# Two PSUM banks for distances and two for sums, in place of three and one, in a deformable-convolution kernel

## The chip, the cores and the metric

One core of one Trainium2 chip. The metric is the device time of one execution in microseconds (us); it is taken as the median of several runs.

## The reference

The input x has shape (8, 32, 64, 64). Two residual blocks follow one another.

- `x = x + L0(group_norm(x))`, where L0 is a bidirectional LSTM along the rows with a linear layer behind it.
- `x = x + L1(group_norm(x))`, where L1 is a convolution block with three branches: a plain 3x3 convolution and two deformable line convolutions, one along each axis. The branches are joined by a 1x1 convolution, normalised, and put through a relu.

The change touches the deformable branches only:

```python
h = relu(batchnorm(depthwise3x3(x)))
off = conv1x1(h)                             # 9 offsets for each pixel
ix = wb + off                                # sampling positions along the axis
s = grid_sample_zeros(x, ix, iy)             # linear interpolation, zeros outside
out = einsum('bchwk,ock->bohw', s, weight)   # 9 taps, 32 channels in, 32 out
```

Along one axis the interpolation weight between a sampling position p and a pixel n is max(0, 1 - |p - n|), the "hat" of their distance. So the sampled sum is a product of a matrix of hats with the pixels, which have been multiplied by the tap weights beforehand.

## The kernel before, in words

The kernel is written engine by engine: each engine has its own instruction stream with its own loops, and they meet at semaphores. The last stage, from about 537 us to 980 us of the span, is the two deformable branches (a = 0 and 1). Its work comes in 64 slots: 2 axes, 16 chunks of 8 image rows each, and 2 halves (`par`) of a chunk. The loops turn every two slots.

In one slot TensorE (PE) does these things, in this order, written out in `slot`:

- `project` (line 931): the pixels of the slot ahead times the tap weights, 64 matmuls into PSUM banks 3 to 6. ScalarE (ACT) copies the first of these banks to SBUF (line 476), VectorE (DVE) the other three (line 706).
- ten "uses" u0 to u9 of the distance banks, for the slot ahead. Nine are `dist` (line 918): 8 matmuls that put p - n into one bank. The fifth, u4, is `project_last` (line 943): 32 matmul passes for the ninth tap. After each use except the first and the last come some groups of `product` (line 964) of the current slot, which multiply its hats with its projected pixels and add all of it up in one bank, the sums. Their numbers behind u0 to u9 are (0, 3, 3, 2, 1, 3, 3, 3, 2, 0) of 20 groups. A group has 4 matmuls, and each appears as two passes in the trace.

ACT takes the projected bank first and then the uses in their order: line 487 turns a bank of distances into absolute values in SBUF, line 481 copies u4. Each read adds one to the semaphore `d_read`. DVE clips the absolute values into hats (line 700), and after its seventh hat of a slot it adds the sums of the slot before onto the result (`gather`, line 720), which adds one to `out_read`; in the second branch a statistics step (line 726) follows each gather. GpSimd (POOL) stages the offsets and pixels one slot ahead (lines 341 and 343).

Before a use, PE waits in `free_bank` until ACT has read what the bank held last. With `USES` at 10, the wait ahead of use u is `d_read >= 10 * slot + USE_FREE[u]`. Before the first group of products PE waits for `out_read`, since there is one bank of sums.

```python
USE_BANK = (0, 1, 2, 0, 1, 2, 0, 1, 2, 1)
USE_FREE = (-3, 0, -1, 1, 2, 3, 4, 5, 6, 8)
Y_BANK, O_BANK = (3, 4, 5, 6), 7
```

So u2 to u8 wait for the read of the use three before them, and u9 for the read of u7, two before it. u0 and u1 wait for reads of the slot before (of u6 and u9).

Of the kernel before, what the change touches and what calls it, by code (L numbers as in the profile page):

```python
# [16 lines left out]
C = 32  # L17
# [17 lines left out]
HROWS = ROWS // 2  # L35
SL = HROWS * S
# [12 lines left out]
def build(nc, x, wx, whh, wlin, gate_bias, gate_ind, cw, fus, dsc, pw, dm, vec, avg, sel, pos, out):  # L49
# [5 lines left out]
    with ctx:  # L55
# [25 lines left out]
        ps = [psum[:, i * CH:(i + 1) * CH] for i in range(8)]  # L81
# [111 lines left out]
        def hat_tile(par, i):  # L193
            return v8[:, par, :, :] if i == 8 else vt[:, par, i // 2, 2 * (i % 2):2 * (i % 2) + 2, :]
# [2 lines left out]


        USES, Y8_USE = 10, 4
        USE_BANK = (0, 1, 2, 0, 1, 2, 0, 1, 2, 1)  # L200
        USE_FREE = (-3, 0, -1, 1, 2, 3, 4, 5, 6, 8)
        def hat_use(i):
            return i if i < Y8_USE else i + 1
        Y_BANK, O_BANK = (3, 4, 5, 6), 7
        NORM_BANK = 7
        DW_AHEAD = 3
        DVE_CH = 6
# [153 lines left out]
        def _(act):  # L361
# [111 lines left out]
            with act.Fori(0, 2 * NCH) as g:  # L473
                for par in range(2):
# [3 lines left out]
                    for u in range(USES):  # L478
                        if u == Y8_USE:
                            act.wait_ge(y8_ready, g * 2 + (par + 1))  # L480
                            nc.scalar.activation(y8[:, par, :, :, :],
                                                 ps[USE_BANK[u]].rearrange("p (r q m) -> p r q m", r=HROWS, q=Q),
                                                 ACT.Copy).then_inc(d_read, 1)
                        else:
                            i = u if u < Y8_USE else u - 1
                            act.wait_ge(d_ready, g * (2 * HATS) + (par * HATS + i + 1))
                            nc.scalar.activation(hat_tile(par, i), ps[USE_BANK[u]].rearrange("p (q n) -> p q n", q=2),  # L487
                                                 ACT.Abs).then_inc(d_read, 1)
# [9 lines left out]
        def _(dve):  # L498
# [40 lines left out]
            def stats_of(src, b, lo=0, hi=NCH // 2):  # L539

                for r in range(lo, hi):
                    n = b * (NCH // 2) + r
                    last = nc.vector.bn_stats(stats[:, n, :], src(b, r))
                return last
# [10 lines left out]
            for n in range(4):  # L555
                dve.wait_ge(x_in[n], 16 * Q)
                last = stats_of(flat(xs), n // 2, (n % 2) * 4, (n % 2) * 4 + 4)
# [135 lines left out]
            def hats(r, g, par, between=None):  # L693

                for i in range(HATS):
                    if i in (0, 1, 3):
                        evac_y(r, g, par, (0, 1, 3).index(i) + 1)
                    v = hat_tile(par, i)
                    dve.wait_ge(d_read, r * (2 * USES) + (g * 2 * USES + par * USES + hat_use(i) + 1))
                    nc.vector.tensor_scalar(v, v, 1.0, 1.0, ALU.min, ALU.subtract).then_inc(v_ready, 1)  # L700
                    if i == 6 and between is not None:
                        gather(*between)
# [6 lines left out]
            def sums_of(a, b, r, par):  # L709

                r4 = ds(r * ROWS + HROWS * par, HROWS)
                return accv[:, b, r4, :] if a == 0 else accv[:, b, :, r4].rearrange("p h w -> p w h")

            def gather(a, b, r, par, count, before=None):

                dve.wait_ge(out_ready, count)
                if before is not None:
                    dve.wait_ge(out_read, count + 1)
                v = sums_of(a, b, r, par)
                nc.vector.tensor_tensor(v, ps[O_BANK][:, 0:SL].rearrange("p (r n) -> p r n", r=HROWS), v,  # L720
                                        ALU.add).then_inc(out_read, 1)
                if before is not None:
                    slot_stats(*before)

            def slot_stats(b, r, par):
                return nc.vector.bn_stats(stats_y[:, ds(r * 2 + (b * NCH + par), 1), :].rearrange("p o s -> p (o s)"),
                                          sums_of(1, b, r, par))

            dve.wait_ge(part3, NCH // 2 + 4)
            for a in range(2):  # L730
                for b in range(2):
# [14 lines left out]
                    with dve.Fori(1, 8) as r:  # L746
                        chunk(r, r - 1, True)
            gather(1, 1, 7, 1, 2 * 2 * NCH, (1, 7, 0))
            dve.wait_ge(out_read, 2 + 2 * 2 * NCH)

# [3 lines left out]
            for c in range(8):  # L754
                v = ds(c * (L // 8), L // 8)
# [5 lines left out]
        def _(pe):  # L761
            mm = nc.tensor.matmul
# [110 lines left out]
            for a in range(2):  # L873
                for b in range(2):
# [8 lines left out]
                    for n in range(8):  # L883
# [7 lines left out]
                        last = mm(ps[n][0:NROW, :], pws[:, a, :], rhs, start=True, stop=True)  # L891
                        if n % 2 == 1:
                            last.then_inc(off_mm, 1)
                    for m, (ready, ready_v, done) in enumerate(((part1, part1_v, rest1), (part2, part2_v, rest2))):
                        for n in range(8):
                            if n % 2 == 0:
                                part_wait(ready, ready_v, a, b, n // 2)
                            last = mm(ps[n][0:NROW, :], dmask[:, m, :],
                                      ob[a][0:ONE_ROW + 1, b * PIX + n * CH:b * PIX + (n + 1) * CH],
                                      start=False, stop=True, skip_group_check=True)  # L900
# [5 lines left out]
            def free_bank(s, slots, u):  # L906

                if not (isinstance(s, int) and (s + slots) * USES + USE_FREE[u] <= 0):
                    pe.wait_ge(d_read, s * USES + (slots * USES + USE_FREE[u]))

            def dist(s, slots, par, i):

                free_bank(s, slots, hat_use(i))
                bank = ps[USE_BANK[hat_use(i)]]
                for e in range(2):
# [20 lines left out]
            def project_last(a, s, slots, par):  # L936

                free_bank(s, slots, Y8_USE)
                for r in range(HROWS):
                    x_r = xc[:, par, r * S:(r + 1) * S]  # L940
                    for j, c in enumerate(COLUMN_TILES):
                        half = slice((j % 2) * C, (j % 2) * C + C)
                        last = mm(ps[USE_BANK[Y8_USE]][c, r * P:(r + 1) * P], x_r[:, half], wm8[:, a, j // 2],  # L943
                                  start=(r == 0), stop=(r == HROWS - 1))
                last.then_inc(y8_ready, 1)

            GROUPS = HROWS * 5
            GROUPS_AFTER = (0, 3, 3, 2, 1, 3, 3, 3, 2, 0)

            def product(s, slots, par, group):  # L950
                k, r = group // HROWS, group % HROWS
                if group == 0:
                    pe.wait_ge(y_read_a, s + (slots + 1))
                    pe.wait_ge(y_read_v, s * (Q - 1) + (slots + 1) * (Q - 1))
                    pe.wait_ge(out_read, s + (slots + 2))
                if r == 0:
                    pe.wait_ge(v_ready, s * HATS + (slots * HATS + min(2 * k + 2, HATS)))
                    if k == 4:
                        pe.wait_ge(d_read, s * USES + (slots * USES + Y8_USE + 1))
                cols = slice(r * S, (r + 1) * S)  # L960
                for q in range(Q):
                    w, v = ((y8[:, par, r, q, :], v8[:, par, q // 2, cols]) if k == 4 else
                            (yt[:, par, q, r, k * C:(k + 1) * C], vt[:, par, k, q, cols]))
                    last = mm(ps[O_BANK][C * q:C * q + C, cols], w, v, start=(group == 0), stop=(group == GROUPS - 1))  # L964
                if group == GROUPS - 1:
                    last.then_inc(out_ready, 1)

            def slot(a, s, slots, par, ahead):

                nslots = 0 if slots is None else slots + 1  # L970
                if ahead:
                    pe.wait_ge(xc_ready, s + (nslots + 1))
                    pe.wait_ge(oc_ready, s + (nslots + 1))
                    project(a, s, nslots, 1 - par)
                for u in range(USES):
                    if ahead and u == Y8_USE:
                        project_last(a, s, nslots, 1 - par)
                    elif ahead:
                        dist(s, nslots, 1 - par, u if u < Y8_USE else u - 1)
                    if slots is not None:  # L980
                        g0 = sum(GROUPS_AFTER[:u])
                        for group in range(g0, g0 + GROUPS_AFTER[u]):
                            product(s, slots, par, group)
# [121 lines left out]
```

## Time and profile before

| What | Value |
|---|---|
| Median of 3 runs | 1018.79 us (1007.47 to 1020.22) |
| The profiled execution's own time | 1020.22 us |
| Its span, first to last instruction | 1018.0 us |
| Mean granted TensorE clock | 0.922 of full speed |
| PE busy | 827.3 us, 81% of the span |
| DVE busy | 743.4 us, 73% |
| ACT busy | 586.7 us, 58% |
| POOL busy | 288.6 us, 28% |

These shares are means over stages with different limits. Only the last stage, some 440 us long, holds the lines that are changed, so it has to be read from stretches of that stage.

### The profile page before, as it was taken

What the parts mean: (1) busy time and instruction counts of PE and PEld (TensorE: products, weight loads), DVE (VectorE), ACT (ScalarE), POOL (GpSimd) and SP (SyncE); (2) the same over time, 40 slices, a digit from 0 to 9 for tenths busy, and PEclk for the clock granted to TensorE, in tenths of its full rate; (3) what the DMA queues carried; (4) which work ended last, traced back from release to release, by engine and by line L of the source; (5) the groups of instructions that cost most, each with busy time, mean ns of one, the idle gap of its engine ahead of it and who ended that gap; (6) DMA issues with size and microseconds to landing.
All of it is one profiled execution on the core that took longest, in us unless ns stands there. A gap on an engine that the chain in (4) does not pass through costs nothing.

```text
span 1018.0 us, 55968 instructions
## 1 busy us (share of the span) xinstructions
PE 827.3 (81%) x24204; PEld 592.1 (58%) x24204; DVE 743.4 (73%) x1481; ACT 586.7 (58%) x1133; POOL 288.6 (28%) x307
## 2 busy tenths in 40 slices
PE   0788888888693369876997999999987999999980
PEld 0455555544341124332225888888876888888870
DVE  4566666645999960583446899999986899999975
ACT  0444444401321246655545788888876888888863
POOL 1121211200199998895001101111010111111103
PEclk9999999956796679887899999999999999999995
DMA  7200000000000000000000000000000000000005
GB/s 195 63 2 1 1 0 0 1 1 1 2 0 0 0 0 0 1 1 1 1 0 4 1 0 0 0 0 0 0 2 5 1 0 0 0 0 0 0 2 165
DMA packets 3876, 11.42 MB, mean 11 GB/s; under 512 B 1235, under 2 KB 1759, under 8 KB 3289
## 3 DMA queue, kind: packets, MB, share of 16 engines
q1 hardware_dynamic: 1698, 4.87, 1.7%
q10 hardware_dynamic: 1369, 3.86, 1.4%
q0 software_dynamic: 768, 2.10, 0.7%
q8 instruction: 31, 0.51, 0.2%
q14 instruction: 10, 0.08, 0.0%
HBM read 6.63 MB, written 4.19 MB: 11 GB/s over the span
## 4 chain that ended last, share of the span: by engine, by line
PE 58%; POOL 19%; DVE 9%; issue 6%; ACT 4%; DMA 2%; POOLq 0%; ACTq 0%; DVEq 0%
POOL wide L323 18%; PE psum L964 14%; PE psum L918 14%; PE psum L931 8%; PE psum L943 6%; PE psum L799 5%; PE psum L891 4%; PE psum L786 3%; DVE wide L586 2%; PE psum L841 2%; DVE wide L589 2%; DMA xs<-in_x_dram 2%; ACT wide L388 1%; ACT wide L392 1%; PE psum L854 1%
## 5 line engine op out<-in xcount | busy, mean ns | idle before, releaser
L487 ACT ACTIVATE wide<-psum 128x512 f32<-128x512 f32 x576 | 304.3, 607 | 11.7 <-PE psum L918 11.6
L700 DVE TENSOR_SCALAR wide<-wide 128x512 f32<-128x512 f32 x576 | 251.1, 454 | 45.2 <-ACT wide L487 34.0
L918 PE MATMUL psum<-wide,sels 110*32 110x256 bf16 x4608 | 220.4, 275 | 3.6 <-issue 2.5
L323 POOL TENSOR_TENSOR wide<-wide,offs 128x512 f32 x80 | 180.4, 2255 | 91.3 <-ACT offs L439 75.7
L964 PE MATMUL psum<-wide 128*32 128x64 f32 x8192 | 195.1, 219 | 10.1 <-issue 8.6
L854 PE MATMUL psum<-img,offs 128*128 x288 | 139.5, 647 | 50.5 <-ACT seq L444 44.6
L964 PEld LDWEIGHTS psum<-wide 128*32 128x32 f32 x8192 | 169.9, 109 | 12.7 <-issue 11.4
L341 POOL COPY wide<-offs 110x256 bf16 (+1 forms) x64 | 26.0, 407 | 414.5 <-PE psum L918 381.4
L706 DVE COPY wide<-psum 128x512 f32<-128x512 f32 x192 | 131.0, 682 | 6.2 <-PE psum L931 5.1
L854 PEld LDWEIGHTS psum<-img,offs 128*128 128x128 f32 x288 | 59.2, 208 | 129.3 <-issue 129.3
L657 DVE SCALAR_TENSOR_TENSOR wide<-img,vecs,wide 128x4096 f32<-128x4096 f32 (+1 forms) x24 | 118.1, 4968 | 0.3
L799 PEld LDWEIGHTS psum<-wide 128*64 128x64 f32 x2048 | 75.9, 140 | 66.1 <-issue 65.4
L439 ACT ACTIVATE offs<-img,vecs 128x512 f32 x80 | 56.6, 720 | 98.9 <-POOL wide L323 98.9
L918 PEld LDWEIGHTS psum<-wide,sels 110*32 110x32 bf16 x4608 | 95.7, 97 | 24.3 <-issue 14.3
L799 PE MATMUL psum<-wide 128*64 128x64 f32 x2048 | 89.7, 229 | 21.4 <-DVE wide L597 19.1
L931 PE MATMUL psum<-wc,wide 32*64 32x128 f32 x4096 | 78.5, 280 | 16.4 <-issue 13.2
L392 ACT ACTIVATE wide<-wide 128x64 f32<-128x64 f32 x128 | 32.8, 256 | 91.7 <-DVE wide L589 91.7
L786 PE MATMUL psum<-wide 128*64 128x256 f32 x512 | 81.8, 386 | 0.5 <-issue 0.5
L931 PEld LDWEIGHTS psum<-wc,wide 32*64 32x64 f32 x4096 | 62.7, 131 | 32.7 <-issue 32.7
L943 PE MATMUL psum<-wide 128*32 128x128 f32 x2048 | 68.1, 273 | 1.6 <-issue 1.6
L476 ACT ACTIVATE wide<-psum 128x512 f32<-128x512 f32 x64 | 38.3, 598 | 49.2 <-PE psum L931 49.2
L597 DVE SCALAR_TENSOR_TENSOR wide<-wide 128x64 f32<-128x64 f32 x128 | 32.2, 252 | 42.4 <-ACT wide L392 42.4
(97 smaller groups left out, 900.5 us busy)
## 6 DMA issues: line engine op xcount, KB each, us to landing
xs<-in_x_dram ACTq DMA_DIRECT2D x8, 256.0 KB, 11.1
xs<-in_x_dram SPq DMA_DIRECT2D x8, 256.0 KB, 9.9
out_dram<-wide SPq DMA_DIRECT2D x16, 128.0 KB, 3.7
out_dram<-wide POOLq DMA_DIRECT2D x16, 128.0 KB, 4.2
offs<-in_cw_dram ACTq DMA_DIRECT2D x1, 576.0 KB
sels<-in_sel_dram ACTq DMA_DIRECT2D x1, 495.0 KB
wide<-in_dsc_dram ACTq DMA_DIRECT2D x1, 288.0 KB
wide<-in_wx_dram SPq DMA_DIRECT2D x1, 256.0 KB
```

The lines of the kernel that those rows point to most:

```text
L323: nc.gpsimd.tensor_tensor(h, h, dwp[:, t - 1], ALU.add).then_inc(dwp_used, 1)
L487: nc.scalar.activation(hat_tile(par, i), ps[USE_BANK[u]].rearrange("p (q n) -> p q n", q=2), ACT.Abs).then_inc(d_read, 1)
L657: ins = nc.vector.scalar_tensor_tensor(dst, src, w, dst, ALU.mult, ALU.add)
L700: nc.vector.tensor_scalar(v, v, 1.0, 1.0, ALU.min, ALU.subtract).then_inc(v_ready, 1)
L706: nc.vector.tensor_copy(yt[:, par, q, :, :], ps[Y_BANK[q]].rearrange("p (r m) -> p r m", r=HROWS)).then_inc(y_read_v, 1)
L786: last = mm(bank[DQ * d:DQ * d + DQ, (g % 2) * GROUP * S:(g % 2 + 1) * GROUP * S], wx_s[:, d, g, :], xst[:, par, d, :, b * S:(b + 1) * S], ...
L799: last = mm(gates[half, g], whh_s[:, g, half], hst[:, (j - 1) % UNROLL, b * S:(b + 1) * S], start=False, stop=True, skip_group_check=True)
L854: last = mm(ps[par], cwf[:, t, :], pad_rows(b, it * (2 * ROWS) + ROWS * par, t // 3, t % 3, ROWS), start=(t == 0), stop=(t == 8))
L918: last = mm(bank[c, e * SL:(e + 1) * SL], sels[:, k, c], oc[0:NROW, par, :], start=(e == 0), stop=(e == 1))
L931: last = mm(ps[Y_BANK[q]][S * e:S * e + S, r * P:(r + 1) * P], xc[c, par, r * S:(r + 1) * S], wcv[c, a, e:8:2, :], start=(r == 0), stop=(r ...
L943: last = mm(ps[USE_BANK[Y8_USE]][c, r * P:(r + 1) * P], x_r[:, half], wm8[:, a, j // 2], start=(r == 0), stop=(r == HROWS - 1))
L964: last = mm(ps[O_BANK][C * q:C * q + C, cols], w, v, start=(group == 0), stop=(group == GROUPS - 1))
```

## The change

Distances use banks 0 and 1 in turn, and bank 2 becomes a second bank of sums beside bank 7, one for each half of a chunk. The wait ahead of use u becomes a wait for the read of the use two before it, for every u. The wait ahead of the first group of products no longer asks for the gather of the slot before, but for that of the slot before that one. No instruction that computes is added or taken away.

```diff
         USES, Y8_USE = 10, 4
-        USE_BANK = (0, 1, 2, 0, 1, 2, 0, 1, 2, 1)
-        USE_FREE = (-3, 0, -1, 1, 2, 3, 4, 5, 6, 8)
+        USE_BANK = (0, 1) * 5
+        USE_FREE = tuple(range(-1, 9))
         def hat_use(i):
             return i if i < Y8_USE else i + 1
-        Y_BANK, O_BANK = (3, 4, 5, 6), 7
+        Y_BANK, O_BANK = (3, 4, 5, 6), (2, 7)
...
-                nc.vector.tensor_tensor(v, ps[O_BANK][:, 0:SL].rearrange("p (r n) -> p r n", r=HROWS), v,
+                nc.vector.tensor_tensor(v, ps[O_BANK[par]][:, 0:SL].rearrange("p (r n) -> p r n", r=HROWS), v,
                                         ALU.add).then_inc(out_read, 1)
...
-                    pe.wait_ge(out_read, s + (slots + 2))
+                    pe.wait_ge(out_read, s + (slots + 1))
...
-                    last = mm(ps[O_BANK][C * q:C * q + C, cols], w, v, start=(group == 0), stop=(group == GROUPS - 1))
+                    last = mm(ps[O_BANK[par]][C * q:C * q + C, cols], w, v, start=(group == 0), stop=(group == GROUPS - 1))
```

## Rows read from the trace of the kernel before

**Rows 1.** Waits, 566 to 750 us: who waited for whom, total us, times, longest

```profile
ACT wide L476 <- PE psum L931: 18.8, 27, 0.9
...
PEld psum L931 <- issue: 11.7, 27, 0.7
```

**Rows 2.** Stretches: length, each engine's busy us (instructions), granted clock, DMA

```profile
539.00:541.00 2.00, 2.00 (x43) 1.09 (x44) 1.42 (x3) 1.95 (x4) 0.00 (x0) 0.56 0.03 8
...
566.00:579.45 13.45, 13.07 (x672) 11.95 (x664) 12.19 (x27) 11.46 (x23) 1.49 (x4) 1.00 0.00 0
...
760.00:800.00 40.00, 30.37 (x1432) 26.46 (x1428) 27.85 (x59) 25.15 (x48) 5.30 (x10) 1.00 0.01 3
```

**Rows 3.** Timeline of one slot, PE: start us, us, line, shapes, count

```profile
625.05 0.62 PE L918 MATMUL psum<-wide,sels 110*32 110x256 bf16 x16
...
625.50 0.51 PE L964 MATMUL psum<-wide 128*32 128x64 f32 x24
...
625.83 0.39 PE L918 MATMUL psum<-wide,sels 110*32 110x256 bf16 x8
...
626.39 0.40 PE L918 MATMUL psum<-wide,sels 110*32 110x256 bf16 x8
...
626.83 1.05 PE L943 MATMUL psum<-wide 128*32 128x128 f32 x32
...
627.82 0.40 PE L918 MATMUL psum<-wide,sels 110*32 110x256 bf16 x8
...
628.38 0.40 PE L918 MATMUL psum<-wide,sels 110*32 110x256 bf16 x8
...
628.93 0.40 PE L918 MATMUL psum<-wide,sels 110*32 110x256 bf16 x8
...
629.49 0.40 PE L918 MATMUL psum<-wide,sels 110*32 110x256 bf16 x8
...
630.08 0.40 PE L918 MATMUL psum<-wide,sels 110*32 110x256 bf16 x8
...
630.87 1.20 PE L931 MATMUL psum<-wc,wide 32*64 32x128 f32 x64 [0.39 <-issue]
...
632.00 0.62 PE L918 MATMUL psum<-wide,sels 110*32 110x256 bf16 x16
```

**Rows 4.** Timeline of the same slot, ACT; the last row from a narrower window

```profile
625.11 0.60 ACT L476 ACTIVATE wide<-psum 128x512 f32<-128x512 f32 x1 [0.48 <-PE psum L931]
...
625.60 2.06 ACT L487 ACTIVATE wide<-psum 128x512 f32<-128x512 f32 x4
...
627.96 0.60 ACT L481 ACTIVATE y<-psum 128x512 f32<-128x512 f32 x1 [0.30 <-PE psum L943]
...
628.45 2.68 ACT L487 ACTIVATE wide<-psum 128x512 f32<-128x512 f32 x5
...
629.40 1.13 ACT L487 ACTIVATE wide<-psum 128x512 f32<-128x512 f32 x2
```

**Rows 5.** Timeline of the stage's first slot, which has no products: PE, PEld, ACT

```profile
538.97 1.93 PE L918 MATMUL psum<-wide,sels 110*32 110x256 bf16 x32
...
540.78 0.81 PEld L943 LDWEIGHTS psum<-wide 128*32 128x32 f32 x32 [0.35 <-ACT wide L487]
...
542.58 0.12 PEld L918 LDWEIGHTS psum<-wide,sels 110*32 110x32 bf16 x8 [0.56 <-ACT y L481]
...
544.05 0.12 PEld L918 LDWEIGHTS psum<-wide,sels 110*32 110x32 bf16 x8 [0.86 <-ACT wide L487]
...
541.93 0.60 ACT L481 ACTIVATE y<-psum 128x512 f32<-128x512 f32 x1 [0.22 <-PE psum L943]
...
544.51 0.60 ACT L487 ACTIVATE wide<-psum 128x512 f32<-128x512 f32 x1
```

**Rows 6.** Timeline of a slot in the second branch: gather, and the next products

```profile
811.30 0.72 DVE L720 TENSOR_TENSOR seq<-psum,seq 128x256 f32 x1
...
812.90 0.51 PE L964 MATMUL psum<-wide 128*32 128x64 f32 x24
```

## Prediction

> **What bounds the kernel now.** Only the last stage contains changed lines, so I read that stage and leave the averages over the whole kernel alone. I began with the list of waits for a stretch of ordinary slots. It has seven kinds of wait in it, and in none does TensorE wait for a semaphore of ScalarE or VectorE: ScalarE waits for TensorE's projections, and TensorE's own gaps ahead of a projection are put down to issue [rows 1]. Next the stretches: over two slots, 13.45 us, TensorE is busy 13.07 us at full clock, VectorE 12.19 and ScalarE 11.46 [rows 2]. So TensorE sets the pace, and ScalarE is not far behind: whatever makes TensorE stand still is paid in full unless TensorE would have stood still later in the same slot anyway. Last the timeline of one slot, engine by engine, because the change moves waits between these two engines, and only single starts and ends show how much room a wait has.
>
> I set the start of u0 (625.05) to 0. TensorE's uses then start at: u0 0, u1 0.22 (two uses of 8 matmuls take 0.62, one 0.40), u2 0.78, u3 1.34, u4 1.78, u5 2.77, u6 3.33, u7 3.88, u8 4.44, u9 5.03 [rows 3]. ScalarE reads the projected bank at 0.06 and u0 at 0.55; four reads take 2.06 with 0.60 for each one, so they follow each other every 0.49. u0's read ends at about 1.15 (1.14 with the 0.59 of a single short read, which I use below), u1's at 1.63, u3's at 2.61; u4's copy runs from 2.91 to 3.51, u7's read starts at 4.35 and so ends at about 4.96 [rows 4].
>
> One hold is there already: u9 waits for u7's read, in both kernels. By the spacing of u3 to u4 (0.44 with two groups between, as between u8 and u9) u9 would start at 4.88; it starts at 5.03, 0.07 behind the end of u7's read [rows 3, 4]. That is 0.15 us per slot which a later start of the whole chain can absorb once.
>
> **What a handover costs.** In the first slot there are no products, TensorE runs into the banks, and the handover lies open [rows 5]. u4's copy ends at 542.53 and the use that waits for it starts at 542.58: 0.05 from read to matmul. u9 starts at 544.05 and its read at 544.51: 0.46 from matmul to read. With 0.60 for the read, one round trip of a bank through a distance use is 0.46 + 0.60 + 0.05 = 1.11 us. For u4 it is 542.58 - 540.78 = 1.80 us in that slot; from the parts in an ordinary slot 1.05 + 0.08 + 0.60 + 0.05 = 1.78 [rows 3, 4].
>
> **The change part by part.** *Three banks to two.* The waits of u0 and u1 come to stand on reads of u8 and u9 of the slot before, which end while TensorE projects: u9's is over at 631.13 and the next u0 starts at 632.00 [rows 3, 4]. They cost nothing while the projection (1.20) covers them; without it they would cost up to a trip. u9 is unchanged. u2 to u8 now wait for the read two uses back, and here there is no cover. I follow the even bank:
> - u2 waits for u0's read, which can't be earlier, since ScalarE must take the projected bank first: 1.14 + 0.05 = 1.19, where it was 0.78. Held 0.41.
> - u2's read starts at 1.19 + 0.46 = 1.65 and ends at 2.25. u3 follows u2 by its groups of products (0.56) at 1.75; u1's read is long over.
> - u4 would start at 2.19 but waits for u2's read: 2.30. Held 0.11.
> - u4's copy ends one long trip later, 2.30 + 1.73 = 4.03. u5 starts at 3.29 and its read, behind the copy, at 3.92, ending at 4.51.
> - u6 would start at 3.85 but waits for that copy: 4.08. Held 0.23. Its read runs from 4.54 to 5.14.
> - u7 at 4.63 (0.55 behind u6; u5's read is over at 4.51). Its read starts at 5.09, by 0.46, and ends at 5.69.
> - u8 at 5.19, just when u6's read lets it go. u9 waits for u7's read: 5.74, where it was 5.03.
>
> So a slot grows by 5.74 - 5.03 = 0.71 us: 0.41 + 0.11 + 0.23 and 0.11 at u9, less the 0.15 that u9 was held before. What comes behind u9 (projection, turn of the loop) keeps its distance to it. All 64 sets of uses meet these waits, the first slot too: there the same steps give 0.74 for u9. 64 x 0.71 = 45.4 us. Queued behind each hold on TensorE are the products of the current slot, and for them wait VectorE's gather and the next projection; ScalarE loses the same time standing, and VectorE, which follows ScalarE, gets more room.
>
> *A deduction.* Around the turn of the branches TensorE has gaps of issue: from 760 to 800 it is busy 30.37 us, where 97% would be 38.8 [rows 2]. In such a gap ScalarE catches up and the holds behind it in that slot vanish. I take ten such slots, here and at the start of the stage, at half price: -3.5 us (bounds 0 and -7).
>
> *One bank of sums to two.* The wait for the gather is moved back by a slot. In the second branch the gather ends at 812.02 and the products that need the bank start at 812.90, so it was over 0.88 us before [rows 6]; they follow u1 without a gap, 0.45 behind u0, as in the first branch [rows 3]. So nothing is gained. VectorE's order isn't changed: its gather stands at the same place in its stream and still waits for the last product.
>
> *What no row shows* is how the products run behind a hold, when TensorE starts from rest. Nearest is u9 in an ordinary slot, held and then followed by the projection: 0.40 for its 8 matmuls, the same as where it isn't held [rows 3]. I take 0. From above: the gap ahead of the projection behind a held u9 is 0.39 of issue at the turn of a loop [rows 3], of which I let half, 0.2, be the restart; for the three new holds that is 0.6 x 64 = 38 us. From below: products could run faster behind a hold, if their issue had run ahead. But the even bank's trips don't contain products; only u7 would move, from 4.63 to 4.56, and with it u9: 0.64 per slot, -4 us.
>
> **The sum.** The profiled execution took 1020.22 us, 2.2 more than its span. 1020.2 + 45.4 - 3.5 = 1062 us, 4.2% above the median of the three runs, in which two lie near the profiled one and one lies 12 us lower.
>
> **A rule that speaks of more.** TensorE was at full clock over the 13.45 us of two ordinary slots and also from 760 to 800, where it was busy only 76% of the time [rows 2]. With 0.71 us more in a slot its busy share becomes 13.07 / 14.87 = 88%, between those two, and I leave the clock where both rows have it. The Trainium skill ("TensorE: Matmul & The Clock Gate", section "A second HAM failure mode: psum-queue depth-cycling") tells of a kernel that cycled through PSUM banks and idled between its groups of matmuls so often that its clock swung between the two levels. The trace before shows no such swing in this stage past its first slot.
>
> **The rivals.**
> - *The clock falls.* In the first slot the granted clock was 0.56 over 539 to 541 [rows 2], near the lower level of 1.2 GHz, and four uses took 1.93 us [rows 5], where at full clock they would need 0.40 + 3 x 0.22 = 1.06. So nine uses would cost 9 x 0.22 = 2 us more per slot, without the projections and products: over 1062 + 126 = 1190 us. Against it speaks the 76% at full clock.
> - *Dearer restarts.* The bound above: 1062 + 38 = 1100 us. For it speaks that a hold empties what TensorE has ahead; against it that a held u9 runs as fast as the others.
> - *The sums were the bound (ends on the other side).* If the first products of a slot were held by the gather, ScalarE would read u0 meanwhile, u2 would lose nothing, and the second bank of sums would take out the hold. It decides where a gather ends later than 0.45 behind the next u0; the trace has it 0.88 us earlier than that. The most it could return is the standing time that shows, 0.39 in a slot with a turn of the loop [rows 3]: 64 x 0.39 = 25 us, 995 us.
> - *The change doesn't do what it says.* If fewer waits than I count really bind, say u2's and u4's reads come before TensorE arrives, then only u6 and u9 are left: 0.11 + 0.23 - 0.15 = 0.2 per slot, 1032 us. It needs u0's read 0.41 us earlier, ahead of the projected bank in ScalarE's fixed order.
>
> **How the numbers follow.** Forecast 0.82, dearer restarts 0.07, the clock 0.02, the waits don't bind 0.06, sums 0.03. Four trips, each uncertain by some 0.03, make 0.12 per slot, 8 us; the deduction and the products' bound take it to 1050 below, the spread of the runs before, 12 us, to 1042; a third to a half of the dearer restarts takes it to 1082 above. A difference of 2% is about what a measurement of this kernel can tell from none. Faster 0.03, within 2% 0.08, slower 0.89.
>
> **What would show it.** In the trace after, the list of waits has TensorE or its weight loads at the distance and last-projection lines waiting for ScalarE's reads, some 0.7 us per slot in all; the timeline of a slot shows u2 about 1.2 us behind u0 and u9 5.7; a slot with a turn of the loop takes 7.66 us, not 6.95; products still follow u1 at once; TensorE's busy time is the same, its share lower. I am wrong if u2 keeps its 0.78, if u9 isn't held by u7's read, if the slots aren't longer by the sum of the holds, or if the clock moves.

## The result, and the profile after

The changed kernel takes 1063.03 us in the median of 12 runs (1048.48 to 1064.88), the kernel before 1018.66 in runs beside it (1006.16 to 1021.81). The ratio is 1.0432, with a 95% interval from 1.0369 to 1.0495: slower. The forecast was 1062 us.

Eight of the twelve runs of either kernel lie some 12 us above the other four, and a ratio leaves out runs over 1.5% above a kernel's fastest, so that it can stand a per cent from the ratio of the medians. The profiled run of after took 1051.58 us (span 1049.8). The two profiled executions differ already ahead of the changed stage, whose first u0 comes at 528.56 us after and at 538.97 before [rows 5]. So I measure the changed stage by itself, from the first u0 to the last u0 that belongs to a set of uses, 63 slots later. Before, that is from 538.97 [rows 5] to

```profile
980.61 0.62 PE L918 MATMUL psum<-wide,sels 110*32 110x256 bf16 x16
```

which is 441.6 us. After, the two ends are

```profile
528.56 1.05 PE L918 MATMUL psum<-wide,sels 110*32 110x256 bf16 x16
...
1012.06 0.62 PE L918 MATMUL psum<-wide,sels 110*32 110x256 bf16 x16
```

483.5 us, 41.9 more. Two ordinary slots, as a stretch (its length, the busy us and instructions of PE, PEld, DVE, ACT and POOL, the granted clock, the DMA share and GB/s):

```profile
600.05:614.99 14.94, 13.95 (x662) 12.09 (x658) 12.22 (x27) 12.16 (x22) 1.49 (x4) 1.00 0.00 0
```

They take 14.94 us where they took 13.45 [rows 2]: 0.745 us a slot in this pair, and 0.73 on average over the slots clear of the start of the stage and of the turn of the branches.

Where it goes is seen first in the list of waits of after, 580 to 780 us (27 slots; total us, times, longest). None of these lines stands in the list of before:

```profile
PEld psum L918 <- ACT wide L487: 10.3, 26, 0.4
...
PE psum L918 <- ACT wide L487: 5.9, 25, 0.2
PEld psum L918 <- ACT y L481: 5.6, 27, 0.2
```

Each slot has one weight load (PEld) held 0.4 us by a read of distances (u2) and one held 0.2 by the copy of u4 (u6). The holds of u4 and u9, of some 0.1 us, are seen by their starts alone. The timeline of one slot of after, PE, shows the same by starts; it answers to [rows 3]:

```profile
607.27 0.62 PE L918 MATMUL psum<-wide,sels 110*32 110x256 bf16 x16
607.72 0.51 PE L964 MATMUL psum<-wide 128*32 128x64 f32 x24
608.47 0.40 PE L918 MATMUL psum<-wide,sels 110*32 110x256 bf16 x8 [0.24 <-ACT wide L487]
...
609.03 0.39 PE L918 MATMUL psum<-wide,sels 110*32 110x256 bf16 x8
...
609.57 1.08 PE L943 MATMUL psum<-wide 128*32 128x128 f32 x32
...
610.58 0.40 PE L918 MATMUL psum<-wide,sels 110*32 110x256 bf16 x8
...
611.37 0.40 PE L918 MATMUL psum<-wide,sels 110*32 110x256 bf16 x8
...
612.49 0.39 PE L918 MATMUL psum<-wide,sels 110*32 110x256 bf16 x8
...
613.03 0.40 PE L918 MATMUL psum<-wide,sels 110*32 110x256 bf16 x8
613.86 1.20 PE L931 MATMUL psum<-wc,wide 32*64 32x128 f32 x64 [0.42 <-issue]
614.99 0.62 PE L918 MATMUL psum<-wide,sels 110*32 110x256 bf16 x16
```

And ACT in that slot, which answers to [rows 4]:

```profile
607.33 0.60 ACT L476 ACTIVATE wide<-psum 128x512 f32<-128x512 f32 x1 [0.47 <-PE psum L931]
607.83 2.25 ACT L487 ACTIVATE wide<-psum 128x512 f32<-128x512 f32 x4
610.72 0.60 ACT L481 ACTIVATE y<-psum 128x512 f32<-128x512 f32 x1 [0.64 <-PE psum L943]
```

Four reads take 2.25 us instead of 2.06 and ACT stands 0.64 ahead of u4's copy instead of 0.30: each engine waits for the other in turn. The products follow u1 0.45 behind u0, as before, so neither kernel waits for the sums there.

### The profile page after: what moved, and what is told of

It reads as the page before. It is cut to its first block, busy times and chain, and to the rows that moved or that the text cites. A ratio compares the mean times of both kernels' runs of the same rounds, so it can differ in the third digit from the quotient of the medians.

```text
span 1049.8 us, 55968 instructions
## 1 busy us (share of the span) xinstructions
PE 842.1 (80%) x24204; PEld 593.0 (56%) x24204; DVE 742.5 (71%) x1481; ACT 608.8 (58%) x1133; POOL 288.0 (27%) x307
## 4 chain that ended last, share of the span: by engine, by line
PE 50%; POOL 18%; ACT 12%; DVE 9%; issue 9%; DMA 2%; ACTq 1%; POOLq 0%; DVEq 0%
POOL wide L323 17%; PE psum L918 11%; PE psum L964 9%; PE psum L931 7%; PE psum L943 6%; PE psum L799 5%; ACT wide L487 4%; PE psum L891 4%; ACT y L481 3%; PE psum L786 3%; DVE wide L586 2%; DVE wide L589 2%; DMA xs<-in_x_dram 2%; ACT wide L388 1%; ACT wide L392 1%
## 5 line engine op out<-in xcount | busy, mean ns | idle before, releaser
L487 ACT ACTIVATE wide<-psum 128x512 f32<-128x512 f32 x576 | 325.8, 598 | 11.6 <-PE psum L918 9.6
L854 PE MATMUL psum<-img,offs 128*128 x288 | 136.6, 637 | 56.8 <-ACT seq L444 50.9
L918 PEld LDWEIGHTS psum<-wide,sels 110*32 110x32 bf16 x4608 | 87.0, 96 | 58.8 <-ACT wide L487 26.9
L799 PEld LDWEIGHTS psum<-wide 128*64 128x64 f32 x2048 | 78.9, 143 | 65.6 <-issue 64.3
L799 PE MATMUL psum<-wide 128*64 128x64 f32 x2048 | 92.0, 232 | 21.6 <-DVE wide L597 19.1
L943 PE MATMUL psum<-wide 128*32 128x128 f32 x2048 | 70.4, 278 | 0.6 <-issue 0.4
L476 ACT ACTIVATE wide<-psum 128x512 f32<-128x512 f32 x64 | 38.3, 598 | 49.4 <-PE psum L931 49.4
L481 ACT ACTIVATE y<-psum 128x512 f32<-128x512 f32 x64 | 38.3, 598 | 43.9 <-PE psum L943 43.9
```

The source lines that it names most:

```text
L799: last = mm(gates[half, g], whh_s[:, g, half], hst[:, (j - 1) % UNROLL, b * S:(b + 1) * S], start=False, stop=True, skip_group_check=True)
L854: last = mm(ps[par], cwf[:, t, :], pad_rows(b, it * (2 * ROWS) + ROWS * par, t // 3, t % 3, ROWS), start=(t == 0), stop=(t == 8))
L918: last = mm(bank[c, e * SL:(e + 1) * SL], sels[:, k, c], oc[0:NROW, par, :], start=(e == 0), stop=(e == 1))
```

## Experiments

Two slots in a row are given below as the first measure, since they don't depend on the stages ahead; pairs of one run differ by up to some 0.06 us. Ratios are to the kernel before, and starts are counted from the u0 of their slot.

**Two distance banks, one bank of sums.** From the kernel before:

```diff
-        USE_BANK = (0, 1, 2, 0, 1, 2, 0, 1, 2, 1)
-        USE_FREE = (-3, 0, -1, 1, 2, 3, 4, 5, 6, 8)
+        USE_BANK = (0, 1) * 5
+        USE_FREE = tuple(range(-1, 9))
```

> Two banks for distances in turn, with the single bank of sums of the kernel before (bank 2 unused). Theory (the whole cost comes from the round trips of the distance banks, the second bank of sums is worth nothing): the same as the changed kernel, 1063 us, two slots in 14.94 us. Rival (the second bank of sums gives something back, so the distances cost more than the change shows): slower than the changed kernel, by up to 0.39 us in each of 64 slots, 1063 to 1088 us.

1062.18 us, ratio to before 1.0465 [1.0400, 1.0530]. u0 and u2 of a slot, and the u0 two slots on:

```profile
627.10 0.62 PE L918 MATMUL psum<-wide,sels 110*32 110x256 bf16 x16
628.29 0.40 PE L918 MATMUL psum<-wide,sels 110*32 110x256 bf16 x8 [0.24 <-ACT wide L487]
...
642.00 0.62 PE L918 MATMUL psum<-wide,sels 110*32 110x256 bf16 x16
```

Two slots take 14.90 us, where both parts together gave 14.94. The second bank of sums returns nothing; the distances carry the whole cost.

**The waits without the banks.** The kernel before with its three banks:

```diff
-        USE_FREE = (-3, 0, -1, 1, 2, 3, 4, 5, 6, 8)
+        USE_FREE = (-1, 0, 1, 2, 3, 4, 5, 6, 7, 8)
```

> The three distance banks of the kernel before, but each use waits for the read of the use two before it, as in the changed kernel. Theory (the waits cost the time, which bank they guard doesn't matter): 1063 us, u2 1.20 us behind u0 and u9 5.76. Rival (the cost lies in the banks themselves, matmuls and reads meeting in two banks instead of three): 1019 to 1030 us, with u2 soon after its products.

1060.98 us, ratio 1.0461 [1.0397, 1.0526]. u0, u2 and u9 of one slot, and the u0 two slots on:

```profile
624.32 0.62 PE L918 MATMUL psum<-wide,sels 110*32 110x256 bf16 x16
625.52 0.40 PE L918 MATMUL psum<-wide,sels 110*32 110x256 bf16 x8 [0.24 <-ACT wide L487]
...
630.08 0.40 PE L918 MATMUL psum<-wide,sels 110*32 110x256 bf16 x8
...
639.27 0.62 PE L918 MATMUL psum<-wide,sels 110*32 110x256 bf16 x16
```

u2 at 1.20, u9 at 5.76, two slots in 14.95 us. So it is the waits that cost, and not that matmuls and reads meet in two banks instead of three.

**Products moved into the holds.** The changed kernel with

```diff
-            GROUPS_AFTER = (0, 3, 3, 2, 1, 3, 3, 3, 2, 0)
+            GROUPS_AFTER = (0, 6, 2, 3, 1, 5, 1, 2, 0, 0)
```

> The changed kernel with the groups of products moved into the holds: (0, 6, 2, 3, 1, 5, 1, 2, 0, 0) behind u0 to u9 in place of (0, 3, 3, 2, 1, 3, 3, 3, 2, 0). Theory (the even bank's chain of trips sets the slot, and it contains no products): TensorE no longer stands still ahead of u2 and u6, and yet u9 still comes about 5.67 us behind u0, 0.07 to 0.09 earlier than in the changed kernel: 1057 to 1063 us. Rival (the cost is TensorE's standing time, so work put into it is won back): the 0.41 and 0.23 us of the holds return, 0.64 us in 64 slots, 1020 to 1030 us.

1060.41 us, ratio 1.0398 [1.0314, 1.0483]. PE from one u0 on; the last line holds u8 and u9 together, and u9, 0.40 ahead of its end, is at 631.74:

```profile
626.04 0.62 PE L918 MATMUL psum<-wide,sels 110*32 110x256 bf16 x16
626.48 0.84 PE L964 MATMUL psum<-wide 128*32 128x64 f32 x48
627.23 0.40 PE L918 MATMUL psum<-wide,sels 110*32 110x256 bf16 x8
...
630.14 0.40 PE L918 MATMUL psum<-wide,sels 110*32 110x256 bf16 x8
...
631.25 0.89 PE L918 MATMUL psum<-wide,sels 110*32 110x256 bf16 x16
```

and its two slots, as a stretch:

```profile
626.04:640.86 14.82, 14.23 (x662) 11.96 (x658) 12.20 (x26) 11.84 (x22) 1.50 (x4) 1.00 0.00 0
```

No idle time is left ahead of u2, and u2 still starts at 1.19, u6 at 4.10 and u9 at 5.70. Two slots take 14.82 us, 0.06 less per slot; the rival needed 13.7. TensorE looks busy for 96% of them, almost the 97% of before [rows 2], and yet the slots are 10% longer. The idle time was a symptom; the chain of trips through the even bank is the cause, and work moved into its holds wins back almost nothing.

**Only u2's wait.** The kernel before with

```diff
-        USE_FREE = (-3, 0, -1, 1, 2, 3, 4, 5, 6, 8)
+        USE_FREE = (-3, 0, 1, 1, 2, 3, 4, 5, 6, 8)
```

> The kernel before with one wait made earlier: u2 waits for the read of u0 and not for the read of u8 of the slot before. Theory (steps of the prediction applied to this wait alone): u2 at 1.19 us behind u0, u4 at 2.19, its copy ends at 3.92, u9 held by u7's read to 5.44 in place of 5.03; 0.41 us in 64 slots, less the slots with gaps of issue, 1043 us. So u2's hold alone is paid in full, since it moves ScalarE's reads too, and nothing is absorbed at u9. Rival (holds add up one by one, and u9's old hold absorbs 0.15 us of it): 0.26 us a slot, 1034 us.

1044.85 us beside 1021.53 for the kernel before, ratio 1.0240 [1.0219, 1.0261]. u0 and u9, and the u0 two slots on:

```profile
623.41 0.62 PE L918 MATMUL psum<-wide,sels 110*32 110x256 bf16 x16
...
628.86 0.40 PE L918 MATMUL psum<-wide,sels 110*32 110x256 bf16 x8
...
637.70 0.62 PE L918 MATMUL psum<-wide,sels 110*32 110x256 bf16 x16
```

In the kernel before, u2 waits for u8 of the slot before, which is four uses back and not three. Here u9 is at 5.45 and two slots take 14.29, 0.42 more per slot. So one wait makes over half of the loss, and u9's old hold absorbs none of it, since ScalarE's reads move along with u2.

**u4 out of the chain.** From the kernel before, one bank of sums:

```diff
+        USE_BANK = (0, 1, 0, 1, 2, 0, 1, 0, 1, 0)
+        USE_FREE = (0, -1, 1, 2, -5, 3, 4, 6, 7, 8)
```

> Distances in turn in banks 0 and 1, the last projection (u4) alone in bank 2, one bank of sums. Theory (u4's long trip of 1.78 us lies in the even bank's chain in the changed kernel and leaves it here): u2 at 1.19, u4 at 2.19 without a hold, u6 at 3.74 without one, u7 held to 4.46 by u5's read, u9 to 5.57 by u7's; 0.54 us a slot in place of 0.75, 1050 us. Rival (the number of banks that distances go through sets the cost, wherever u4 goes): as the changed kernel, 1063 us.

1051.58 us beside 1021.53, ratio 1.0286 [1.0246, 1.0325]. u0, u7 and u9 of one slot; u8, u9 and the projection at the turn of the loop of the next, whose u0 is at 629.21; and the u0 two slots on:

```profile
622.17 0.62 PE L918 MATMUL psum<-wide,sels 110*32 110x256 bf16 x16
...
626.64 0.40 PE L918 MATMUL psum<-wide,sels 110*32 110x256 bf16 x8
...
627.75 0.40 PE L918 MATMUL psum<-wide,sels 110*32 110x256 bf16 x8
...
634.25 0.39 PE L918 MATMUL psum<-wide,sels 110*32 110x256 bf16 x8
...
634.79 0.40 PE L918 MATMUL psum<-wide,sels 110*32 110x256 bf16 x8
635.58 1.20 PE L931 MATMUL psum<-wc,wide 32*64 32x128 f32 x64 [0.39 <-issue]
636.72 0.62 PE L918 MATMUL psum<-wide,sels 110*32 110x256 bf16 x16
```

u7 at 4.47, u9 at 5.58, two slots in 14.55 us: 0.55 a slot. Of the change's 0.745, some 0.2 comes from having the long trip of u4 in the bank that the next distances need.

**The hold that was there before.** The kernel before with u9 in the third place of the rotation:

```diff
+        USE_BANK = (0, 1, 2, 0, 1, 2, 0, 1, 2, 0)
+        USE_FREE = (0, -2, -1, 1, 2, 3, 4, 5, 6, 7)
```

> The kernel before with u9 in bank 0 instead of bank 1, so that u9 too waits for the read three uses back (u6) and not for u7; the next u0 then waits for u9's read, under the projection. Theory (u9's hold of 0.15 us in the kernel before is real and TensorE sets the pace otherwise): u9 4.88 us behind u0, 0.15 us less in each of 64 slots, 9.6 us, 1009 us. Rival (the hold only moves, to the next u0 or to ScalarE's projected bank): no change, 1019 us.

998.33 us beside 1019.25, ratio 0.9825 [0.9752, 0.9898]: faster than both kernels, though by less than 2% than the kernel before. u0 and u9 of a slot, the projection at the turn of the loop, and the u0 two slots on:

```profile
621.89 0.62 PE L918 MATMUL psum<-wide,sels 110*32 110x256 bf16 x16
...
626.77 0.40 PE L918 MATMUL psum<-wide,sels 110*32 110x256 bf16 x8
627.34 1.20 PE L931 MATMUL psum<-wc,wide 32*64 32x128 f32 x64 [0.17 <-issue]
...
634.82 0.62 PE L918 MATMUL psum<-wide,sels 110*32 110x256 bf16 x16
```

u9 is at 4.88, as worked out, but two slots take 12.93 us, 0.52 less and not 0.30: at the turn of the loop the projection follows u9 by 0.57 us, where it was 0.79 [rows 3]. Two more runs take that apart.

**u9's old wait put back, its new bank kept.** Against the run before:

```diff
-        USE_FREE = (0, -2, -1, 1, 2, 3, 4, 5, 6, 7)
+        USE_FREE = (0, -2, -1, 1, 2, 3, 4, 5, 6, 8)
```

> The run that put u9 into bank 0 gained 0.52 us in two slots, more than twice 0.15: its u9 came 4.88 us behind u0 and the gap ahead of the projection at the turn of the loop fell from 0.78 to 0.57 us behind u9. Here u9 stays in bank 0 and gets only its old wait back, for u7's read. Theory (the hold makes both, by standing right ahead of the turn of the loop): u9 at 5.03, the gap at 0.78 again, two slots in 13.45 us, 1019 us. Rival (the bank of u9 or the next u0's freed wait made the gain): two slots in 12.9 to 13.1 us, 998 to 1004 us.

1020.62 us beside 1021.13 (ratio 1.0106 [1.0075, 1.0137]). u0, u9, the projection at the turn and the u0 two slots on:

```profile
625.50 0.62 PE L918 MATMUL psum<-wide,sels 110*32 110x256 bf16 x16
...
630.53 0.40 PE L918 MATMUL psum<-wide,sels 110*32 110x256 bf16 x8
631.32 1.20 PE L931 MATMUL psum<-wc,wide 32*64 32x128 f32 x64 [0.39 <-issue]
...
638.95 0.62 PE L918 MATMUL psum<-wide,sels 110*32 110x256 bf16 x16
```

u9 at 5.03, the gap 0.79 and two slots in 13.45 us: all of the gain is gone, so it was the wait.

**A hold at u8 instead.** Against the run with u9 in the third place:

```diff
-        USE_FREE = (0, -2, -1, 1, 2, 3, 4, 5, 6, 7)
+        USE_FREE = (0, -2, -1, 1, 2, 3, 4, 5, 7, 7)
```

> As the run with u9 in bank 0, but u8 waits for the read two uses back (u6) in place of three: a hold of 0.09 us that stands 0.44 us of work further from the turn of the loop. Theory (what a hold costs beyond itself at the turn depends on how much work stands between): u8 at 4.53, u9 at 4.97, and the distance from u9 to the projection at the turn between 0.57 and 0.78, so two slots in 13.11 to 13.32 us, 1004 to 1012 us. Rival (only u9's hold does that, a hold at u8 costs just itself): the distance 0.57, two slots in 13.11, 1004 us.

1012.96 us beside 1021.13, ratio 0.9996 [0.9942, 1.0050]: the whole time can't tell these apart, so the slots have to. u0, u8, u9, the projection at the turn and the u0 two slots on:

```profile
624.00 0.62 PE L918 MATMUL psum<-wide,sels 110*32 110x256 bf16 x16
...
628.53 0.40 PE L918 MATMUL psum<-wide,sels 110*32 110x256 bf16 x8
628.99 0.39 PE L918 MATMUL psum<-wide,sels 110*32 110x256 bf16 x8
629.56 1.20 PE L931 MATMUL psum<-wc,wide 32*64 32x128 f32 x64 [0.18 <-issue]
...
637.14 0.62 PE L918 MATMUL psum<-wide,sels 110*32 110x256 bf16 x16
```

u8 is held to 4.53, u9 is at 4.99, and the projection follows it by 0.57 (by 0.62 in half of the turns). Two slots take 13.14 us. The rival holds here: a hold one use earlier costs little more than itself, 0.10 a slot; it is the one right ahead of the turn that costs 0.22 more. The hold at u8 is also the smaller one, 0.09 against 0.15, but that isn't the reason: with u4 out of the chain u9 was held by only 0.10 (0.54 behind u8, where 0.44 is unheld), and the projection followed by 0.79. (The rival's 1004 us were too low for its own two slots: 0.31 less in 32 pairs is 10 us.)

## Why the prediction was right, and where its steps missed

- *TensorE sets the pace, so a hold is paid in full.* Held: 0.73 us a slot in a stage where TensorE had been busy 97%. It is the runs on u2 alone and on moved products that show what "in full" means: the loss is the length of the chain, and TensorE's idle time is only its trace.
- *The even bank's steps.* Forecast for u2, u4, u6, u8 and u9: 1.19, 2.30, 4.08, 5.19, 5.74. Measured: 1.20, 2.30, 4.10, 5.22, 5.76. Per slot 0.71 was forecast; on average a slot without a turn of the loop grew by 0.72 (7.23 against 6.50), one with it by 0.74 (7.70 against 6.96). That the projection keeps its distance from u9 held: at the turn it is 0.80 on average before and 0.81 after; the 0.83 of the slot shown is one of the longer ones.
- *The deduction.* Its size was about right, its reason isn't shown. It was to be ten slots at half price, 3.5 us. From u0 to u0, 56 of the 63 slots grew by 0.73 each, 41.1 us in all. The other seven, three at the start of the stage and four at the turn of the branches, grew by 0.8 us together, 4.4 less than at that price. But they scatter by more than that: the first took 9.59 us instead of 6.73 and the two behind it took 1.9 less than before. The first ran throughout at the lower of the two levels (1.2 GHz), where before only its first two us were near it (0.56 [rows 2]). The first slot of after, and all behind the second:

```profile
528.56:538.15 9.59, 8.59 (x174) 4.63 (x170) 5.56 (x12) 6.03 (x11) 1.22 (x2) 0.50 0.02 3
...
545.82:1012.06 466.24, 427.89 (x20013) 370.02 (x20009) 380.28 (x823) 371.14 (x671) 53.48 (x120) 1.00 0.00 1
```

- *The sum.* The stage grew by 41.9 us, which is 45.4 - 3.5 to the tenth, and the median came out within about 1 us. That close a hit is partly luck: 0.02 too little in each ordinary slot, 1.5 us in all, is balanced by 0.9 too little in the deduction and by the last of the 64 sets, which ends outside this stretch.
- *The sums' bank.* Worth nothing, shown by the run with one bank of them. In the trace of before the gather ends at least 0.86 us ahead of the products that need the bank, in every slot of the stage.
- *Restart behind a hold.* 0 was taken, and u3 follows the held u2 by 0.56, as an unheld one.
- *The list of waits.* It was to show some 0.7 us a slot, and a wait at the last projection too. It shows 0.6 (0.4 at u2 and 0.2 at u6), and none there.
- *TensorE's busy time stays the same.* This missed: two slots have 13.95 us of it in place of 13.07, so the share is 93%, not 88. The rows show where most of it comes from: before, the products ahead of u2 ended 0.18 us behind u2's start, and that time counted once [rows 3]; with u2 held nothing lies over it. u4 and u6 add 0.09 and 0.17 in the same way. The Trainium skill ("Trainium Kernel Development and Optimization", section "Performance Expectations") calls matmul busy time a bad measure of how close a kernel is to its roofline, as matmuls are pipelined, and the share of weight loads a good one. The trace agrees: the weight loads' share fell from 89% (11.95 of 13.45 us) to 81% (12.09 of 14.94).
- *The clock.* Behind the second slot the granted clock was 1.00 to the end of the stage, with two listed holds in every slot, so the rival on the clock didn't come about. The low clock of the first slot isn't due to the waits alone: in the run with one bank of sums, which has the same waits, that slot took 7.69 us at 0.87. The Trainium skill ("TensorE: Matmul & The Clock Gate", section "A second HAM failure mode: psum-queue depth-cycling") tells of a kernel that cycles through PSUM banks and idles so often between its groups of matmuls that the clock swings between its two levels. This trace shows no such swing behind the second slot.
- *u9's hold as 0.15 that can be absorbed once.* Its size was right, its price not: it also cost 0.22 at each turn of the loop, 0.26 per slot in all, and with u2 alone held it absorbed nothing.

## What to carry to other kernels

With a ring of buffers between two engines, work out the whole round trip (write, handover, read, handover: here 1.11 us, 1.78 for the long use) and follow one buffer through a period: no trip of it may be longer than the work that the writer has until it needs that buffer again. From u2 to u4 a trip of 1.11 us met 1.00 us of work, and from u4 to u6 one of 1.78 met 1.55; the differences are the holds of 0.11 and 0.23. Idle time on the writer shows where that fails but not what to move: other work put into the holds won back 0.06 of 0.745 us, taking one wait from u9 won 0.26. Moving a wait back is worth something only where an engine stands at it; the second bank of sums moved one that had 0.88 us to spare.

## What the hardware showed beside that

In this loop a wait of TensorE right ahead of the turn costs more than it holds: the turn takes 0.57 us from the last use to the next projection without a hold, 0.79 with one of 0.15 or of 0.10 us at that use, and 0.57 to 0.62 with one of 0.09 us a use earlier. Why that is so stays open; no run here changed the turn itself.
